# 8x8 triangular inverses by substitution on compact data, in place of doublings of 128x128 products

## The chip, the cores and the metric

The kernel runs on one core of a Trainium2 chip. The metric is the device time of one execution in microseconds; a plain number is the median of several executions. All arithmetic is fp32.

## What is computed

A batch of 64 vectors passes through three parts, each added to the last.

```python
h = tok(x)                                   # einsum('bg,egp->bep', x, weight * mask) + bias; b 64, e 16, p 128, g 5000
h = h + attn(layernorm(h))                   # input projection, two fast-weight layers with a feed-forward between
h = h + ffn(layernorm(h))                    # product-key experts: 8 heads, top 8 of 128x128, 64 table rows a token

def delta_rule(q, k, v, beta):               # in each fast-weight layer, over the 16 positions of a sequence
    def step(W, inp):
        qt, kt, vt, bt = inp
        wk = einsum('bhde,bhe->bhd', W, kt)
        W = W + einsum('bhd,bhe->bhde', bt * (vt - wk), kt)
        return W, einsum('bhde,bhe->bhd', W, qt)
```

The recurrence over 16 positions is a unit triangular system for each sequence and head: the new values solve (1 + strictly lower part of beta * K K^T) z = beta * v. The kernel solves it in two 8-position halves: inverses of the 8x8 diagonal blocks, the 8x8 block off the diagonal, and the inverses again. This case changes how the inverses of the 8x8 blocks are made.

## The kernel before, in words

The 1,024 tokens (64 sequences of 16) are 8 tiles of 128 tokens. First the expert weights stream in (L253 to L259), are masked on VectorE (L556) and multiplied on TensorE (L961). Then the 8 tiles go through a software pipeline that is written out by hand: each engine has a function `step(f, m, t, c, d)`, in which up to five tiles are in five stages. `f` is in the first fast-weight layer (l = 0), `m` in the feed-forward and at the start of the second layer, `t` ends the second layer (l = 1) and makes the expert scores, `c` picks experts and takes its table rows, `d` ends its sums. The calls are `step(0, None, ...)`, `step(1, 0, ...)`, `step(2, 1, 0, ...)`, `step(3, 2, 1, 0, ...)`, a hardware loop of four full steps, `step(None, 7, 6, 5, 4)`, `step(None, None, 7, 6, 5)`, and an end for the last tiles (L906 to L938 on VectorE). Nothing reorders the work: each engine runs its list, and semaphores hold an instruction until its input is there.

GpSimd does one thing (L276 to L300): for each tile it copies the 64 row numbers of `idx_now` (L283) as soon as VectorE has written them (`idx_ready`, L721, the end of `pair_numbers`), and then issues 64 indirect DMAs (L291), each of one table row per token. They count on `got[0]` to `got[7]`, eight a counter. VectorE's `dot(experts, c, 0..5)` (L739, L742) waits for the first six counters inside the step; parts 6 and 7 of the same tile are taken in the next step, as `d`. So the row numbers of the next tile come after `dot(experts, c, 5)`, the end of that step, and the head of the next one on VectorE: layer norms (L805), `move_scores` and `move_outs` of tile `t`, `pair_tops`, `move_masked`, `project`, `end_feed`, a layer norm, and `pair_numbers` (L826).

The solve of a tile and layer works on 8 matrices of 128x128 (one a head, 16 tokens of a sequence form a block on the diagonal), as two halves of four heads. `scores` (L1016) makes U = K K^T scaled and S = K Q^T; ScalarE moves U (`move(..., P_U, u_raw, 0)`, L365); VectorE takes the 1x1-off-diagonal part into `t2t` by a predicated copy (L649), the 8x8 off-diagonal part into `u8` (L650), and S under its mask into `s_m` (L656). Then the inverse doubles from 1 to 2 to 4 to 8: `turn_blocks` (L1040), `blocks_2`, `blocks_4`, `blocks_4_off`, `blocks_8` (all L1022) on TensorE, `move` of P_T2, P_T4, P_T4T and P_T8T on ScalarE (L365), `move_masked` of P_A2 and P_A4 on VectorE (L662). `solve_first`, `solve_off` and `solve_last` apply it to the right side; `outputs` (L1089) follows. TensorE's records count each fp32 matmul twice, so a set of four heads of one `multiply` shows as x8.

Of the kernel before, what the change touches and what calls it, by code (L numbers as in the profile page):

```python
# [39 lines left out]
K = 8  # L40
# [24 lines left out]
(P_U, P_S, P_T2, P_A2, P_T4, P_T4T, P_A4, P_T8T, P_Y, P_W, P_Z) = range(1, 12)  # L65
PRODUCTS = 11

(V_T2T, V_U8, V_S, V_A2, V_A4, V_R) = range(1, 7)
MOVED_V = 6
(C_U, C_T2, C_T4, C_T4T, C_T8T, C_Y, C_Z) = range(1, 8)  # L70
MOVED_C = 7
# [7 lines left out]
def build(nc, weight, x_t, mask, packed, bias, rows, fconst, iconst, table, h_dram, out):  # L79
    with ExitStack() as ctx:  # L80
# [10 lines left out]
        fc_sb = sb("fc_sb", [P, 3 * P + K])  # L91
        ic_sb = sb("ic_sb", [P, 3 * P], I32)
# [11 lines left out]
        ident = fc_sb[:, 0:P]  # L104
        mask_u8 = fc_sb[:, P:2 * P]
        mask_s = fc_sb[:, 2 * P:3 * P]
        iota8 = fc_sb[:, 3 * P:3 * P + K]
        m1t, m2, m4 = (ic_sb[:, P * n:P * (n + 1)] for n in range(3))
# [40 lines left out]
        u_raw, u8, s_m = halves("u_raw"), halves("u8"), halves("s_m")  # L149
        t2, t2t, a2, a4 = halves("t2_"), halves("t2t_"), halves("a2_"), halves("a4_")  # L150
        t4, t4t, t8t = halves("t4_"), halves("t4t_"), halves("t8t_")
# [34 lines left out]
        def bank(n, lo=0, hi=512):  # L186
# [3 lines left out]
        SOLVE = ((3, 4), (5, 6))  # L190
# [29 lines left out]
                                     for name in ("product", "moved_v", "moved_c"))  # L220
        scores_used = sem("scores_used")
# [82 lines left out]
        def _(act):  # L304
            act.wait_ge(w_used, RING)
            act.dma_start(fc_sb[:, :], fconst).then_inc(consts_landed, 16)
            act.dma_start(ic_sb[:, :], iconst).then_inc(consts_landed, 16)
# [5 lines left out]
            act.wait_ge(consts_landed, 16 * (3 + P // S))  # L313
# [87 lines left out]
            def step(f, m, t, c, d):  # L401


                if t is not None:
                    move(t, 1, P_U, u_raw, 0)
# [5 lines left out]
                if t is not None:  # L411
                    move(t, 1, P_T2, t2, 0, halves=(0,))
                if f is not None:
                    move_norm(f, 0)
                if t is not None:
                    move(t, 1, P_T2, t2, 0, halves=(1,))
# [4 lines left out]
                if t is not None:  # L421
                    move(t, 1, P_T4, t4, 1)
                    move(t, 1, P_T4T, t4t, 0)
# [6 lines left out]
                if t is not None:  # L430
                    move(t, 1, P_T8T, t8t, 0)
# [12 lines left out]
                if f is not None:  # L444
                    move(f, 0, P_U, u_raw, 0)
# [894 lines left out]
```

## Time and profile before

| what | value |
|---|---|
| median of 3 runs (lowest, highest) | 1055.95 us (1051.37, 1056.11) |
| the profiled execution: its own time | 1058.27 us |
| its span, first to last instruction | 1056.5 us |
| mean granted TensorE clock | 0.88 of full |
| busy: PE, DVE, ACT, POOL | 763.1, 652.4, 446.0, 495.9 us |

The profile page is one profiled execution. Its chain of work that ended last is followed backward from the last instruction; "issue" there is time for which the profile shows no wait. In timeline rows the bracket at the end is the idle time of the engine just before, and who ended it. The granted clock is that of TensorE: 1.00 is 2.4 GHz and 0.50 is 1.2 GHz.

### The profile page before, as it was taken

Reading aid. Unit: us, or ns where it says so; the run is one execution under the profiler, and the core shown is the slowest. Engines: PE = TensorE matmul, PEld = TensorE weight load, DVE = VectorE, ACT = ScalarE, POOL = GpSimd, SP = SyncE. Lnnn points to the kernel's source line nnn. Section 1 sums busy time; section 2 is a strip of 40 time slices with the busy share of each in tenths; the row PEclk is TensorE's granted clock in tenths of the full one; section 3 lists DMA queues with packets and bytes.
Section 4 is the critical chain, followed back from the end, with each engine's and each line's share of the span. In section 5 each row is a group of like instructions: output and inputs, shape, how many; then the busy total and the mean of one; then the engine's idle time right before and its main releaser. Section 6 shows DMA issues by size and latency. Waiting matters only on the chain.

```text
span 1056.5 us, 16623 instructions
## 1 busy us (share of the span) xinstructions
PE 763.1 (72%) x5048; PEld 615.3 (58%) x5048; DVE 652.4 (62%) x2877; ACT 446.0 (42%) x1540; POOL 495.9 (47%) x524
## 2 busy tenths in 40 slices
PE   3777739598888878896989799888977558515224
PEld 1111118386777768795878688677967457414214
DVE  3778743346567767785777677687776656534122
ACT  0000014345553655556476556635583453323123
POOL 0000000000002776677377657737776777777773
PEclk9999968789999998998899899988998869857667
DMA  9999840000000333333133323313333333333332
GB/s 344 370 373 373 294 149 2 0 1 2 1 2 21 105 105 92 86 108 100 50 105 107 90 60 107 104 51 100 107 106 86 107 106 100 108 102 102 105 105 60
DMA packets 55599, 118.66 MB, mean 112 GB/s; under 512 B 9056, under 2 KB 38376, under 8 KB 55144
## 3 DMA queue, kind: packets, MB, share of 16 engines
q0 software_dynamic: 24576, 67.14, 22.0%
q1 hardware_dynamic: 29976, 46.38, 12.6%
q10 hardware_dynamic: 976, 4.35, 1.1%
q8 instruction: 26, 0.43, 0.2%
q14 instruction: 45, 0.37, 0.1%
HBM read 116.78 MB, written 1.05 MB: 112 GB/s over the span
## 4 chain that ended last, share of the span: by engine, by line
POOL 35%; PE 19%; issue 15%; DVE 14%; DMA 11%; ACT 4%; DVEq 0%; POOLq 0%; SPq 0%; PEldq 0%; ACTq 0%; PEld 0%
POOL ring L291 35%; DMA ring<-weight 8%; PE ps L1022 8%; ACT eqk L342 2%; DVE ring L556 2%; DMA ring<-table,idx_now 2%; PE ps L1136 2%; DVE rs L597 1%; PE ps L961 1%; PE ps L1016 1%; DVE rs L600 1%; DVE mask_mem L742 1%; PE ps L984 1%; PE ps L987 1%; DVE u L650 1%
## 5 line engine op out<-in xcount | busy, mean ns | idle before, releaser
L291 POOL DMA_INDIRECT ring<-table,idx_now x512 | 493.8, 964 | 160.8 <-issue 152.7
L1136 PE MATMUL ps<-ring,mask_mem 128*128 128x128 f32 x1024 | 151.6, 311 | 123.2 <-ACT mask_mem L398 121.8
L1136 PEld LDWEIGHTS ps<-ring,mask_mem 128*128 128x128 f32 x1024 | 143.0, 224 | 130.0 <-ACT mask_mem L398 109.4
L742 DVE SCALAR_TENSOR_TENSOR mask_mem<-ring,q_now 128x128 f32<-128x128 f32 x512 | 114.1, 287 | 125.1 <-DMA ring<-table,idx_now 124.9
L283 POOL COPY idx_now<-idx_all 128x64 uint32 (+1 forms) x8 | 1.9, 236 | 385.9 <-DVE idx_all L721 385.6
L398 ACT ACTIVATE mask_mem<-fc_sb,val 128x128 f32<-128x128 f32 x512 | 155.4, 405 | 9.1 <-DVE val L760 7.5
L556 DVE TENSOR_TENSOR ring<-ring,mask_mem 128x1024 f32<-128x1024 f32 x78 | 90.9, 1221 | 24.3 <-DMA ring<-weight 24.3
L961 PE MATMUL ps<-ring,x_mem 128*64 128x512 f32 x312 | 87.0, 649 | 25.7 <-DVE ring L556 23.1
L342 ACT ACTIVATE eqk<-ps,nmax 128x64 f32<-128x64 f32 x256 | 76.4, 342 | 12.2 <-DVE nmax L609 12.2
L961 PEld LDWEIGHTS ps<-ring,x_mem 128*64 128x64 f32 x312 | 17.1, 141 | 96.3 <-DVE ring L556 92.6
L365 ACT ACTIVATE t<-ps 128x512 f32<-128x512 f32 x64 | 37.2, 596 | 83.1 <-PE ps L1022 53.4
L390 ACT ACTIVATE th<-g_ 128x16 f32<-128x16 f32 (+1 forms) x33 | 7.2, 219 | 152.6 <-DVE g_ L752 152.5
L662 DVE COPY_PREDICATED a<-ic_sb,ps 128x512 f32<-128x512 int32 x64 | 45.6, 729 | 40.2 <-PE ps L1022 38.3
L1022 PE MATMUL ps<-t,u_raw 128*128 128x128 f32 x512 | 66.1, 284 | 2.0 <-ACT t L365 2.0
L1022 PEld LDWEIGHTS ps<-t,u_raw 128*128 128x128 f32 x512 | 62.7, 200 | 4.1 <-ACT t L365 4.1
L1022 PEld LDWEIGHTS ps<-rhs_v,t8t 128*128 128x128 f32 x512 | 60.2, 191 | 3.4 <-issue 1.9
L1022 PE MATMUL ps<-rhs_v,t8t 128*128 128x64 f32 x512 | 62.1, 274 | 0.0
L342 ACT ACTIVATION_READ_ACCUMULATOR eqk<-ps,nmax 128x1 f32 x256 | 60.1, 235 | 0.0
L317 ACT ACT_TABLE_LOAD x1 | 1.3, 1283 | 129.7 <-PEq L967 129.7
L609 DVE TENSOR_REDUCE nmax<-ps 128x8 f32<-128x512 f32 x32 | 22.1, 689 | 34.7 <-PE ps L992 25.9
L742 DVE DVE_READ_ACCUMULATOR mask_mem<-ring,q_now 128x1 f32 x512 | 41.6, 81 | 0.0
L365 ACT ACTIVATE t8t<-ps 128x512 f32<-128x512 f32 x32 | 19.1, 597 | 48.8 <-PE ps L1022 48.8
(139 smaller groups left out, 1393.7 us busy)
## 6 DMA issues: line engine op xcount, KB each, us to landing
ring<-weight SPq DMA_DIRECT2D x26, 1536.0 KB, 12.2
ring<-table,idx_now POOLq DMA_INDIRECT x512, 2.8
mats<-packed ACTq DMA_DIRECT2D x1, 2820.0 KB, 9.4
mask_mem<-mask SPq DMA_DIRECT2D x1, 2496.0 KB
x_mem<-x_t SPq DMA_DIRECT2D x1, 1248.0 KB
mats<-packed ACTq DMA_DIRECT2D x1, 845.0 KB, 7.4
h_dram<-h_cols SPq DMA_DIRECT2D x2, 256.0 KB, 3.2
h_tok<-h_dram SPq DMA_DIRECT2D x1, 512.0 KB, 4.0
```

The source lines that it names most:

```text
L291: pool.indirect_dma_start(out=rows_got[:, s, :], out_offset=None, in_=table, in_offset=bass.IndirectOffsetOnAxis(ap=idx_now[:, n, s:s + 1] ...
L342: nc.scalar.activation(eqk[:, j, :], bank((KB, QB)[n], D * h, D * (h + 1)), ACT.Exp, bias=nmax[:, j:j + 1], accum_out=esum[:, j:j + 1]).th ...
L365: nc.scalar.activation(dst[f][:, :, :], bank(SOLVE[f][n], 0, H // 2 * width), ACT.Copy).then_inc(moved_c[l][f], 1)
L398: last = nc.scalar.activation(diag[:, m % 2, k, :], ident, ACT.Copy, scale=val[:, s:s + 1])
L556: v.tensor_tensor(w, w, m.unsqueeze(1).broadcast_to([P, S // 2, P]), ALU.mult).then_inc(masked, 1)
L597: line.did(v.scalar_tensor_tensor(rs2, rs, var2, rs, ALU.mult, ALU.mult))
L609: v.tensor_reduce(nmax[:, j:j + H], bank((KB, QB)[n]).rearrange("p (j d) -> p j d", d=D), AX.X, ALU.max, negate=True).then_inc(nmax_ready[ ...
L662: v.copy_predicated(dst[f][:, :, :], masks(m), four(f, n)).then_inc(moved_v[l][f], 1)
L742: line.did(v.scalar_tensor_tensor(prod[:, k, :], rows_got[:, s, 0:P], 1.0, q_now[:, :], ALU.mult, ALU.mult, accum_out=xd[:, s - CS * c:s - ...
L961: last = nc.tensor.matmul(summed(half, j), x_mem[:, B * c:B * (c + 1)], w[:, S // 4 * j:S // 4 * (j + 1), k, :], start=False, stop=(c == G ...
L1022: last = mm(bank(SOLVE[g][n], w * i, w * (i + 1)), lhs[:, i, :], rhs[:, i, :], start=True, stop=True)
L1136: last = mm(bank(UP, 0, P), diag[:, m % 2, k, :], rows_got[:, s, P:2 * P], start=(s == 0), stop=(s == SLOTS - 1))
```

## The change

The inverse of each 8x8 block is no longer doubled up from 128x128 products. It is computed as compact data, 8 numbers for each token and head, by forward substitution over rows.

- ScalarE, `move_slabs`: of U in PSUM only the four 32x32 squares on the diagonal are moved, for all 8 heads at once, into `slabs` (four ACTIVATEs of 32x256). The banks of `SOLVE` are renumbered so that U of both halves lies in adjacent banks. The moves of u_raw, T2, T4, T4T and T8T go (10 ACTIVATEs of 128x512 a solve).
- VectorE, `pick_near`: a multiply by `own_slab` and a sum over 4 give `near`, the token's own 8 columns (128x64). `move_far` is the old L650. The four predicated copies L649 and L662 a half, six a solve in all, go.
- TensorE, `select_rows`: seven matmuls with constant selection matrices spread row k of each 8x8 block to all its 8 tokens; in place of `turn_blocks`, `blocks_2`, `blocks_4`, `blocks_4_off` and `blocks_8` (48 matmuls a solve).
- VectorE, `substitute`: for each of 7 rows a multiply (row in PSUM by a broadcast column of `inv`) and an add, each of the 14 held until the one before it is done. `spread_inverse`: two 128x512 multiplies by `own_block` put `inv` on the diagonal of `t8t`.
- All of `pick_near`, `substitute` and `spread_inverse` stands at one place of a step, between `move_outs` of the first half and what came behind `move_outs` of the second: ahead of `pair_tops(c)` for layer 1, ahead of `dot(experts, c, 0)` for layer 0.
- The constants: `iconst` (192 KB) goes and `fconst` grows from 128x392 to 128x1344 fp32. At set-up one copy takes the place of six.

```diff
+            def move_slabs(t, l):
+                for f in range(2):
+                    act.wait_ge(product[l][f], at(t, PRODUCTS, P_U))
+                act.nop(nofuse=True)
+                u = ps[:, 512 * SOLVE[0][0]:512 * (SOLVE[1][0] + 1)].rearrange("p (h q) -> p h q", h=H)
+                for r in range(SLABS):
+                    rows = slice(SLAB * r, SLAB * (r + 1))
+                    nc.scalar.activation(slabs[rows, :, :], u[rows, :, rows], ACT.Copy).then_inc(slabs_moved[l], 1)
...
+            def pick_near(line, t, l):
+                dve.wait_ge(slabs_moved[l], at(t, SLABS, SLABS))
+                line.did(v.tensor_tensor(owned[:, :, :], slabs[:, :, :],
+                                         own_slab.unsqueeze(1).broadcast_to([P, H, SLAB]), ALU.mult))
+                line.settle()
+                v.tensor_reduce(near[:, :, :], owned[:, :, :].rearrange("p h (c i) -> p h i c", i=N8), AX.X,
+                                ALU.add).then_inc(near_ready[l], 1)
+            def substitute(line, t, l):
+                for k in range(ROWS):
+                    n = N8 - 1 - k
+                    if k in (0, FIRST_ROWS):
+                        dve.wait_ge(rows_ready[l], at(t, 2, 1 if k == 0 else 2))
+                    row = row_bank(k, ROW_AT[k], ROW_AT[k] + H * n).rearrange("p (h i) -> p h i", h=H)
+                    line.did(v.tensor_tensor(grown[:, :, k + 1:N8], row,
+                                             inv[:, :, k:k + 1].broadcast_to([P, H, n]), ALU.mult))
+                    line.settle()
+                    before = inv[:, :, k + 1:N8] if k else id8[:, 1:N8].unsqueeze(1).broadcast_to([P, H, n])
+                    line.did(v.tensor_tensor(inv[:, :, k + 1:N8], grown[:, :, k + 1:N8], before, ALU.add))
+                    line.settle()
+            def spread_inverse(t, l):
+                for f in range(2):
+                    heads = inv[:, H // 2 * f:H // 2 * (f + 1), :]
+                    v.tensor_tensor(t8t[f][:, :, :].rearrange("p h (c i) -> p h c i", i=N8),
+                                    heads.unsqueeze(2).broadcast_to([P, H // 2, P // N8, N8]),
+                                    own_block.unsqueeze(1).unsqueeze(3).broadcast_to([P, H // 2, P // N8, N8]),
+                                    ALU.mult).then_inc(moved_v[l][f], 1)
...
                 if t is not None:
-                    move_scores(t, 1)
-                    move_outs(t, 1)
+                    move_outs(t, 1, halves=(0,))
+                    pick_near(second, t, 1)
+                    move_far(t, 1)
+                    move_outs(t, 1, halves=(1,))
+                    substitute(second, t, 1)
+                    spread_inverse(t, 1)
                 if c is not None:
                     pair_tops(c)
-                if t is not None:
-                    move_masked(t, 1, P_A2, a2, 0, m2, halves=(0,))
...
+            def select_rows(t, l):
+                pe.wait_ge(near_ready[l], at(t, 1, 1))
+                pe.wait_ge(moved_v[l][0], at(t, MOVED_V, V_U8))
+                for k in range(ROWS):
+                    if k == FIRST_ROWS:
+                        pe.wait_ge(moved_v[l][1], at(t, MOVED_V, V_U8_SECOND))
+                    last = mm(row_bank(k, ROW_AT[k], ROW_AT[k + 1]), select[:, k, :], near[:, :, k + 1:N8],
+                              start=True, stop=True)
+                    if k in (FIRST_ROWS - 1, ROWS - 1):
+                        last.then_inc(rows_ready[l], 1)
```

The order on VectorE in the loop's step, from the masked scores to the second input of the feed-forward (REGISTER_ALU and ISA rows are register work and waits). Before, around `pair_tops` (`a_0` and `a_1` are the two halves of a2):

```order
400 L694 MAX top<-mask_mem 128x8 x8
401 L533 REGISTER_ALU
402 L696 TENSOR_TENSOR shifted<-top 128x64
403 L699 MAX_INDEX topi<-top,mask_mem 128x8 x8
...
411 L662 COPY_PREDICATED a_0<-ic_sb,ps 128x512
412 L815 TENSOR_TENSOR mask_mem<-mask_mem,rows_sb 128x128
413 L533 REGISTER_ALU
414 L662 COPY_PREDICATED a_1<-ic_sb,ps 128x512
415 L784 REGISTER_ALU
416 L785 TENSOR_TENSOR xs<-ps,rows_sb 128x128
```

Now, at the same place, up to the first instruction of `pair_tops` (L724):

```order
450 L698 TENSOR_TENSOR s_m<-ps,fc_sb 128x512
451 L664 ISA
452 L665 TENSOR_TENSOR owned<-slabs,fc_sb 128x256
453 L547 ISA
454 L668 TENSOR_REDUCE near<-owned 128x64
455 L660 TENSOR_TENSOR u<-ps,fc_sb 128x512 x2
456 L698 TENSOR_TENSOR s_m<-ps,fc_sb 128x512
457 L676 ISA
458 L678 TENSOR_TENSOR grown<-ps,inv 128x8x7
...
485 L682 TENSOR_TENSOR inv<-grown,inv 128x8
486 L547 REGISTER_ALU
487 L689 TENSOR_TENSOR t8t<-inv,fc_sb 128x512 x2
488 L724 TENSOR_TENSOR mask_mem<-best 128x512
```

The predicated copies behind `pair_tops` are gone, and the whole substitution (14 instructions, rows 458 to 485) and its spreading stand ahead of it.

On TensorE in the same step, now (`near` is the compact U, `fc_sb` the selection matrices; L1118 is `feed_in`, L1124 `feed_out`, L1150 `up`):

```order
182 L1074 MATMUL ps<-near,fc_sb 128x56
183 L1074 MATMUL ps<-near,fc_sb 128x48
184 L1073 REGISTER_ALU
185 L1074 MATMUL ps<-near,fc_sb 128x40
...
189 L1074 MATMUL ps<-near,fc_sb 128x8
190 L1118 MATMUL ps<-mask_mem,mats 128x128 x4
191 L1010 MATMUL ps<-mats,normed_ft 128x128
192 L1147 REGISTER_ALU
193 L1150 MATMUL ps<-ring,mask_mem 128x128 x8
```

The seven small matmuls stand where `turn_blocks` stood, and the `blocks` sets that stood behind L1118, L1124 and L1150 are gone.

## Rows read from the trace of the kernel before

**Rows 1.** Page: engines' busy time, and the DMA rate in 40 slices of the span

```profile
PE 763.1 (72%) x5048; PEld 615.3 (58%) x5048; DVE 652.4 (62%) x2877; ACT 446.0 (42%) x1540; POOL 495.9 (47%) x524
GB/s 344 370 373 373 294 149 2 0 1 2 1 2 21 105 105 92 86 108 100 50 105 107 90 60 107 104 51 100 107 106 86 107 106 100 108 102 102 105 105 60
```

**Rows 2.** POOL: its waits (total, times, longest), its gathers, its copies of row numbers

```profile
POOL idx_now L283 <- DVE idx_all L721: 385.6, 6, 335.1
L291 POOL DMA_INDIRECT ring<-table,idx_now x512 | 493.8, 964 | 160.8 <-issue 152.7 <-POOL idx_now L283 7.2 <-PE ps L1136 0.6
335.60 0.24 POOL L283 COPY idx_now<-idx_all 128x64 uint32<-128x64 uint32 x1 [335.14 <-DVE idx_all L721]
425.25 0.23 POOL L283 COPY idx_now<-idx_all 128x64 uint32<-128x64 uint32 x1 [7.70 <-DVE idx_all L721]
520.50 0.23 POOL L283 COPY idx_now<-idx_all 128x64 uint32 x1 [12.63 <-DVE idx_all L721]
...
797.10 0.23 POOL L283 COPY idx_now<-idx_all 128x64 uint32 x1 [3.54 <-DVE idx_all L721]
879.23 0.23 POOL L283 COPY idx_now<-idx_all 128x64 uint32 x1 [0.22 <-issue]
```

**Rows 3.** Timeline of DVE, one loop step: last dot part, then the head

```profile
489.17 0.29 DVE L742 SCALAR_TENSOR_TENSOR mask_mem<-ring,q_now 128x128 f32<-128x128 f32 x1 [3.76 <-DMA ring<-table,idx_now]
...
501.36 0.72 DVE L649 COPY_PREDICATED t2t<-ic_sb,ps 128x512 f32<-128x512 int32 x1
501.98 0.68 DVE L650 TENSOR_TENSOR u<-ps,fc_sb 128x512 f32<-128x512 f32 x1
...
509.62 0.74 DVE L662 COPY_PREDICATED a<-ic_sb,ps 128x512 f32<-128x512 int32 x1 [0.19 <-DVE posf L705]
510.25 0.27 DVE L815 TENSOR_TENSOR mask_mem<-mask_mem,rows_sb 128x128 f32<-128x128 f32 x1
510.65 0.73 DVE L662 COPY_PREDICATED a<-ic_sb,ps 128x512 f32<-128x512 int32 x1
511.28 0.27 DVE L785 TENSOR_TENSOR xs<-ps,rows_sb 128x128 f32<-128x128 f32 x1
512.24 0.29 DVE L796 TENSOR_TENSOR mask_mem<-mask_mem,ps 128x128 f32<-128x128 f32 x1 [0.69 <-PE ps L1110]
```

**Rows 4.** Groups by line: short instructions of VectorE, and ScalarE's 128x256 move (busy us, mean ns)

```profile
L621 DVE TENSOR_TENSOR rb<-beta,rsum 128x8 f32<-128x8 f32 x16 | 2.7, 169 | 0.6
L696 DVE TENSOR_TENSOR shifted<-top 128x64 f32<-128x64 f32 x8 | 1.8, 226 | 0.3
L668 DVE TENSOR_TENSOR rhs_v<-ps,rhs_v 128x256 f32<-128x256 f32 x32 | 13.1, 422 | 38.2 <-PE ps L1022 38.2
L365 ACT ACTIVATE y<-ps 128x256 f32<-128x256 f32 x64 | 24.1, 415 | 21.4 <-PE ps L1022 21.4
```

**Rows 5.** Timeline of PE, first tile, layer 0: S, and `solve_first` behind the doublings

```profile
165.44 2.55 PE L1016 MATMUL ps<-eq_t,h_cols 128*128 128x256 f32 x8
178.74 1.96 PE L1022 MATMUL ps<-rhs_v,t8t 128*128 128x64 f32 x16
```

**Rows 6.** Windows: busy time of PE, PEld, DVE, ACT, POOL, then PEclk, DMA

```profile
170.00:174.00 4.00, 4.00 (x36) 3.81 (x35) 1.47 (x2) 0.60 (x1) 0.00 (x0) 1.00 0.00 0
192.00:196.00 4.00, 3.40 (x13) 2.74 (x13) 0.77 (x4) 1.21 (x5) 0.00 (x0) 0.50 0.00 0
490.00:521.00 31.00, 24.13 (x155) 21.77 (x153) 23.09 (x101) 14.02 (x41) 14.04 (x15) 0.78 0.22 65
```

**Rows 7.** Timelines of PE and DVE in the third step (f = 2, t = 0)

```profile
260.60 0.27 PE L975 MATMUL ps<-fc_sb,normed_f 128*128 128x128 f32 x1
...
281.74 0.72 DVE L649 COPY_PREDICATED t2t<-ic_sb,ps 128x512 f32<-128x512 int32 x1
...
289.68 0.89 DVE L678 MAX8 best<-ps 128x8 f32<-128x128 f32 x4 [0.81 <-PE ps L1127]
...
291.75 0.87 DVE L678 MAX8 best<-ps 128x8 f32<-128x128 f32 x4
...
303.07 1.08 PE L984 MATMUL ps<-mats,mask_mem 128*128 128x512 f32 x2
```

More of the change, by code:

```diff
@@ L62 @@
 EARLY = OFF["out0"]
[L65 to L71, printed above, removed]
+(P_U, P_S, P_Y, P_W, P_Z) = range(1, 6)
+PRODUCTS = 5
+(V_S, V_U8, V_T8T, V_R) = range(1, 5)
+(V_U8_SECOND, V_S_SECOND) = range(1, 3)
+MOVED_V = 4
+(C_Y, C_Z) = range(1, 3)
+MOVED_C = 2
+N8 = 8
+SLABS = 4
+SLAB = P // SLABS
+ROWS = N8 - 1
+FIRST_ROWS = 2
+ROW_AT = [H * (N8 * k - k * (k + 1) // 2) for k in range(N8)]
 NORMS = 5
@@ L76, with build @@
 SP = SLOTS // PARTS
-def build(nc, weight, x_t, mask, packed, bias, rows, fconst, iconst, table, h_dram, out):
+def build(nc, weight, x_t, mask, packed, bias, rows, fconst, table, h_dram, out):
     with ExitStack() as ctx:
@@ L147, in halves @@
             return [sb(f"{name}{g}", [P, H // 2, width]) for g in range(2)]
-        u_raw, u8, s_m = halves("u_raw"), halves("u8"), halves("s_m")
-        t2, t2t, a2, a4 = halves("t2_"), halves("t2t_"), halves("a2_"), halves("a4_")
-        t4, t4t, t8t = halves("t4_"), halves("t4t_"), halves("t8t_")
+        u8, s_m, t8t = halves("u8"), halves("s_m"), halves("t8t_")
+        slabs = sb("slabs", [P, H, SLAB])
+        owned = sb("owned", [P, H, SLAB])
+        near = sb("near", [P, H, N8])
+        grown = sb("grown", [P, H, N8])
+        inv = sb("inv", [P, H, N8])
         y = halves("y", D)
@@ L220, in build @@
                                      for name in ("product", "moved_v", "moved_c"))
+        slabs_moved, near_ready, rows_ready = ([sem(f"{name}{n}") for n in range(2)]
+                                               for name in ("slabs_moved", "near_ready", "rows_ready"))
         scores_used = sem("scores_used")
@@ L656, in move_outs @@
                     v.tensor_tensor(s_m[f][:, :, :], four(f, 1), masks(mask_s), ALU.mult).then_inc(moved_v[l][f], 1)
-            def move_masked(t, l, p, dst, n, m, halves=(0, 1)):
-                for f in halves:
-                    dve.wait_ge(product[l][f], at(t, PRODUCTS, p))
-                    hold()
-                    v.copy_predicated(dst[f][:, :, :], masks(m), four(f, n)).then_inc(moved_v[l][f], 1)
             def add_right(t, l, halves=(0, 1)):
@@ L816, in step @@
                     middle.settle()
-                if t is not None:
-                    move_masked(t, 1, P_A2, a2, 0, m2, halves=(1,))
                 if f is not None:
@@ L855, in step @@
                 if f is not None:
-                    move_scores(f, 0)
                     move_outs(f, 0, halves=(0,))
+                    pick_near(first, f, 0)
+                    move_far(f, 0)
+                    move_outs(f, 0, halves=(1,))
+                    substitute(first, f, 0)
+                    spread_inverse(f, 0)
                 if c is not None:
                     dot(experts, c, 0)
-                if f is not None:
-                    move_outs(f, 0, halves=(1,))
-                if c is not None:
                     dot(experts, c, 1)
                     cube(experts, 0)
-                if f is not None:
-                    move_masked(f, 0, P_A2, a2, 0, m2)
                 if c is not None:
@@ L1198, in step @@
                 if t is not None:
-                    blocks_8(t, 1)
                     solve_first(t, 1)
@@ L1319 @@
     assert packed.shape == (P, PACKED)
-    fconst, iconst = constants()
+    fconst = constants()
     arrays = {
```

116 lines of the change are left out of this document (33 added, 83 removed).

## The prediction

> **What bounds the kernel now.** I read the page first, then who GpSimd waits for, then the timelines of VectorE, TensorE and ScalarE around each of those waits. No engine is full: TensorE is busy 763.1 us, VectorE 652.4, GpSimd 495.9 [rows 1]. The reader should see a chain with three parts in [rows 2]. Until 335.60 GpSimd has nothing to do: the weights stream in, and the first tile goes through both layers alone or nearly so. Then 8 tiles of gathers follow, at (493.8 + 152.7) / 512 = 1.26 us each, 80.8 us a tile, 82 with the copy. Between them lie five waits for VectorE's row numbers, together 385.6 - 335.1 = 50.5 us: 7.70, 12.63 in the first full loop step (the other two alike), 3.54 at 797.10. From 879.23 on there is none: the last two tiles run at GpSimd's own pace, and the end follows them at a fixed distance.
>
> So two things carry the time. The **ramp** is what happens before 335.60. The **head** of a step on VectorE is what happens between the sixth `dot` part and the next row numbers: in a loop step VectorE stands 3.76 us for that part at 489.17 and hands over numbers just before 520.50 [rows 2, 3]. Everything else in a step (the whole layer-0 solve of tile f, the back half of the layer-1 solve) lies beside the gathers and has those 3.76 us to spare.
>
> **What the change takes and adds in the ramp.** Four solves are exposed there.
>
> Tile 0, layer 0, alone. Before, `solve_first` starts at 178.74 [rows 5]. Now: U of both halves is done at about 165.6, when S begins [rows 5]. ScalarE moves four slabs of 256 columns, 0.42 us each alone [rows 4] and less when overlapped, 1.4 in all: 167.0. VectorE then does `move_outs` of half 0 (0.6, the spacing of such instructions: 501.36 to 501.98 [rows 3]), `owned` (0.42 plus its wait, [rows 4]) and the reduction (0.35 to 0.42), 0.8 together, two `move_far` (1.2), `move_outs` (0.6). The seven selections run behind the last three: 14 records at 1.96 / 16 = 0.12 us [rows 5], the first four behind the first `move_far`. Then 14 dependent instructions of 56 to 8 elements. By [rows 4] one of 8 elements takes 0.17 and one of 64 takes 0.23; with 0.03 for each held start I take 0.20 to 0.26, 0.23 on average, **3.2 us for the 14**. The first spread takes 0.6. Sum: 167.0 + 0.6 + 0.8 + 1.2 + 0.6 + 3.2 + 0.6 = 174.0, against 178.74: 4.7 us earlier, if TensorE runs as fast as before.
>
> It may not. The granted clock is 1.00 while the doublings run and 0.50 behind a layer norm in which TensorE only waits [rows 6]. The change takes just the work that kept TensorE busy ahead of `solve_first`, and leaves 3 us in which it has nothing. `solve_first`, `solve_off` and `solve_last` take 1.8 us each at 2.4 GHz; if the first of them and a part of the second run at 1.2 GHz, that costs 1.5 to 2.3. I take 3.2 us of gain for this solve, between 2.3 and 4.7. TensorE: Matmul & The Clock Gate, in the Trainium skill (Part 1), says the same in its own terms: the slow clock is the default, and activity releases it; by that rule alone the gain would be at the low end each time.
>
> Tile 1, layer 0 (second step) has the same shape: 3.2 us (2.3 to 4.7).
>
> Tile 0, layer 1 (third step, first half). Here the solve hardly bounds: what waits is `turn_norm` of tile f on TensorE at 260.60 [rows 7], behind `blocks_4_off`. Now VectorE's layer norm is later instead (the head below), and TensorE idles ahead of it. Gain 0.7 (0 to 2.5, the upper end if `blocks_8`, 1.8 us, also leaves the path at full clock).
>
> Tile 2, layer 0 (third step, second half). TensorE reached `keys_values(m, 1)` at 303.07 [rows 7] through all doublings. Now VectorE is late next: from 281.74, 7.7 us to the end of the spreading, 0.4 for `res`, four `key_tops` at 291.75 - 289.68 = 2.07 us, 298.1. Gain 4.6 (3.5 to 4.9).
>
> Ramp: 3.2 + 3.2 + 0.7 + 4.6 = **-11.7 us** (-8.3 to -16.8). Against it stand larger constants: 128x1344 fp32 are 672 KB in place of 196 + 192, 284 KB more at 373 GB/s [rows 1] while the weights stream: **+0.8**. The five copies saved at set-up lie beside the first tile's trip through memory: nothing.
>
> **What it does to the head.** VectorE is nearly without gaps there, so instructions count one by one. Removed: two L649 (0.62 each), two L662, one with a 0.19 us wait (0.82 and 0.63) [rows 3]: 2.7. Added: `owned` and the reduction 0.8, the 14 at 3.2, two spreads 1.25: 5.3. **+2.6 us a head**, and this is where the change moves work onto the path: before, the doublings of the layer-1 solve went on in TensorE and ScalarE beside `pair_tops`; now the whole inverse stands ahead of it. The wait of 0.69 us for `feed_out` [rows 3] goes in the loop steps, since VectorE asks later: +1.9 there. At the low clock (0.78 on average over that stretch, [rows 6]) the last five selections, 10 records, take 2.4 us behind the second `move_far`, against 1.6 of cover (`move_outs` and four of the 14): with the transit some 0.5 more wait in each of the three loop heads.
>
> Heads: tiles 0, 1 and 5, 2.6 each; tiles 2, 3, 4, 2.4 each; tile 6, whose numbers came just as GpSimd was free (0.22 idle [rows 2]) and whose head has no norms to cover the slabs, but two waits for TensorE that go, 2.0; tile 7 has no solve. **+17.0 us.**
>
> The unknown price in it is that of the 14. No row has a product of PSUM with a broadcast in steps of 8 elements. From below: 0.17 as for 8 elements [rows 4], 2.4 us, which is 0.8 less a head, 5.6 in all. From above: 0.30 each, nearer to the 0.42 of 256 elements, is 1.0 more a head, 7 in all. I take 0.23, because the size (32 on average) lies between the two nearest rows. Seven of the 14 read PSUM, but L785 (from PSUM) and L815 (from SBUF) both take 0.27 [rows 3], so I add nothing. The Trainium skill differs: VectorE: DVE Perf Modes, in its section on the TRN2 errata, gives 58 cycles and the elements for SBUF but 120 for PSUM, that is 65 ns more for each of the 49 such products, an estimate of 3.2 us for all heads; here the row decides.
>
> What leaves ScalarE (ten 128x512 moves a solve) and the second halves of the steps lies beside the gathers: nothing. It is covered by the 3.76 us and by `dot` waiting for the gathers.
>
> **Sum.** -11.7 + 0.8 + 17.0 = +6.1 us against the profiled execution's 1058.27, which is 2.3 above the median of the runs. On the median: 1055.95 + 6.1 = **1062.0 us**, 0.6% slower. A measurement of this kernel tells about 0.5%, 5.3 us, from no change.
>
> **Rivals.**
> - *The clock holds.* TensorE has enough to do in the ramp to stay at 2.4 GHz. Then the ramp gives 16.8, the loop heads lose no 0.5: -16.8 + 0.8 + 15.5 = -0.5, 1055.5. For it: the third step is dense. Against it: 0.50 at 192 us behind a short idle stretch [rows 6]. 0.22.
> - *Cheap small instructions and a held clock* (the other side). If the 14 start at 0.17 us, each head costs 1.8, with a held clock the ramp gives 0.8 more in each of four solves: -20.0 + 0.8 + 9.9 = -9.3, 1046.7. It decides at 14 instructions under about 2.7 us together with a clock of 1.00 in the ramp. For it: L621 [rows 4]. Against it: held starts, and 56 elements are not 8. 0.13.
> - *Strided data are slow.* The reduction sums elements 8 apart and the products write segments in steps of 8; if that makes each of the 14 take 0.30 us and doubles the reduction, a head costs 1.4 more and the ramp gives 5.6 less: +6.1 + 9.8 + 5.6 = +21.5, 1077.5. No row shows such a reading. SBUF — State Buffer, in the Trainium skill (Door 1), says that an access to a new 16-byte line pays, which would hit the reduction; no row here shows it. 0.12.
> - *The saving is not there at all*, because the second half of a step is what bounds the loop: excluded by the 3.76 us.
>
> **How the numbers follow.** My own case 0.53, with 1055 to 1068 as its range, of which 0.15 falls within 0.5% of no change. Faster by over 0.5%: 0.13 + 0.02. Within: 0.20 + 0.15 = 0.35. Slower: 0.38 + 0.12 = 0.50. The range reaches from 1049 (the held clock with somewhat cheap instructions) to 1070 (my case with its bounds); left out are most of the two outer rivals.
>
> **What would show it.** The first copy of row numbers at about 327 to 330 (335.60 + 0.8 - 11.7 + 2.6 = 327.3) in place of 335.60; `solve_first` of the first tile at 174; the 14 at 3.2 us; loop waits of GpSimd at 15.0 in place of 12.63, 10.3 in place of 7.70, about 6 in place of 3.54, and a new one of 2 at tile 6; granted clock at 0.50 behind the first substitutions. The prediction is wrong if the loop waits don't grow, or if the first copy comes before 322 or after 332.

## The result and the profile after

| | before | after |
|---|---|---|
| median | 1056.03 us (4 runs) | 1084.45 us (4 runs, 1083.91 to 1086.34) |
| ratio, 95% interval | | 1.0281, 1.0247 to 1.0314 |
| profiled execution, span | 1058.27, 1056.5 us | 1084.18, 1082.4 us |
| mean granted TensorE clock | 0.88 | 0.78 |

Slower, as forecast, but by 28 us where 6 were forecast. From the page after, the busy time of the engines and the granted clock in 40 slices; then the clock of the page before:

```profile
PE 700.2 (65%) x3864; PEld 542.4 (50%) x3864; DVE 667.7 (62%) x3064; ACT 381.3 (35%) x1444; POOL 493.6 (46%) x524
PEclk9999956576966969888798788879886866856655
```

```profile
PEclk9999968789999998998899899988998869857667
```

TensorE has 63 us less to do and ScalarE 65 less; it bought nothing. In slices 6 to 10 (135 to 271 us) the clock is at 5, 6, 5, 7 and 6 tenths; before, it was at 6, 8, 7, 8 and 9 there. Where the time is, GpSimd's copies of the row numbers tell, from its timeline (answers to [rows 2]):

```profile
345.96 0.23 POOL L302 COPY idx_now<-idx_all 128x64 uint32<-128x64 uint32 x1 [345.50 <-DVE idx_all L757]
438.22 0.23 POOL L302 COPY idx_now<-idx_all 128x64 uint32<-128x64 uint32 x1 [10.19 <-DVE idx_all L757]
534.42 0.30 POOL L302 COPY idx_now<-idx_all 128x64 uint32 x1 [14.64 <-DVE idx_all L757]
...
816.78 0.35 POOL L302 COPY idx_now<-idx_all 128x64 uint32 x1 [8.79 <-DVE idx_all L757]
905.43 0.35 POOL L302 COPY idx_now<-idx_all 128x64 uint32 x1 [6.89 <-DVE idx_all L757]
987.43 0.24 POOL L302 COPY idx_now<-idx_all 128x64 uint32 x1
```

Subtract neighbours and the span falls into a ramp, seven distances and a tail. This is the measure that the rest uses, since a wait alone also moves with GpSimd's own pace:

| us | first copy (tile 0) | distances, up to the copies of tiles 1 to 7 | tail |
|---|---|---|---|
| before | 335.60 | 89.65, 95.25, 95.28, 95.59, 85.73, 82.13, 82.35 | 94.9 |
| after | 345.96 | 92.26, 96.20, 96.16, 95.46, 90.74, 88.65, 82.00 | 95.0 |
| difference | +10.4 | +2.6, +1.0, +0.9, -0.1, +5.0, +6.5, -0.4: +15.5 | 0.0 |

Together +25.9 us, all of the difference of the spans. Forecast were -8.3 for the first copy and +14.4 for the distances. (The forecast's +17.0 is for seven heads; the 2.6 of tile 0 lie ahead of the first copy and are in the -8.3.)

**The ramp.** TensorE and windows of the first tile's solve in layer 0 (answers to [rows 5] and [rows 6]; the columns are those of the rows before):

```profile
170.21 1.79 PE L1074 MATMUL ps<-near,fc_sb 128*128 128x56 f32 x14 [1.58 <-DVE u L660]
175.09 3.68 PE L1053 MATMUL ps<-rhs_v,t8t 128*128 128x64 f32 x16 [3.09 <-DVE t8t L689]
178.56 3.62 PE L1053 MATMUL ps<-y,u 128*128 128x64 f32 x16
```

```profile
175.00:186.00 11.00, 10.91 (x52) 10.79 (x54) 1.48 (x4) 1.52 (x4) 0.00 (x0) 0.50 0.00 0
186.00:200.00 14.00, 8.01 (x40) 6.68 (x38) 4.41 (x27) 2.37 (x8) 0.00 (x0) 0.50 0.00 0
226.00:240.00 14.00, 12.47 (x52) 10.40 (x52) 3.68 (x10) 3.73 (x20) 0.00 (x0) 0.54 0.00 0
300.00:320.00 20.00, 19.11 (x84) 14.87 (x85) 7.72 (x29) 7.63 (x39) 0.00 (x0) 0.57 0.00 0
```

Two of the same windows in the kernel before:

```profile
175.00:186.00 11.00, 10.40 (x97) 9.74 (x95) 2.31 (x4) 3.93 (x9) 0.00 (x0) 1.00 0.00 1
226.00:240.00 14.00, 13.92 (x111) 11.69 (x110) 4.43 (x11) 7.01 (x32) 0.00 (x0) 1.00 0.01 1
```

The reader should see that the inverse itself is as fast as forecast: `solve_first` starts at 175.09 instead of 178.74, although the tile starts 1.1 us later (its first `turn_norm` is at 146.47 instead of 145.36), so 4.8 us earlier by the tile's own time. But behind the 3.09 us in which TensorE stood, every set takes 3.6 to 3.7 us instead of 1.96, and the granted clock stays at 0.50 (1.2 GHz) for the whole 11 us, where it was 1.00, and through the norms behind them, where it was 0.76. The three sets end the lead: the outputs start at 185.52 instead of 184.20. The same happens behind the substitutions of the second and third step (0.54 from 226 us and 0.57 from 300 us; 1.00 in both windows before).

**The head of a step.** VectorE, groups by line and shape (busy us, mean ns, idle before), and the head of tile 6's numbers in VectorE's and TensorE's timelines:

```profile
L668 DVE TENSOR_REDUCE near<-owned 128x64 f32<-128x256 f32 x16 | 9.7, 604 | 0.5
L665 DVE TENSOR_TENSOR owned<-slabs,fc_sb 128x256 f32<-128x256 f32 x16 | 6.7, 416 | 0.8 <-ACT slabs L394 0.6
L682 DVE TENSOR_TENSOR inv<-grown,fc_sb 128x56 f32<-128x56 f32 x16 | 3.5, 222 | 0.5
L678 DVE TENSOR_TENSOR grown<-ps,inv 128x56 f32<-128x56 f32 x16 | 3.4, 212 | 11.9 <-PE ps L1074 11.9
L678 DVE TENSOR_TENSOR grown<-ps,inv 128x8 f32<-128x8 f32 x16 | 2.8, 173 | 0.6
```

```profile
886.60 0.68 DVE L698 TENSOR_TENSOR s_m<-ps,fc_sb 128x512 f32<-128x512 f32 x1
891.19 0.22 DVE L678 TENSOR_TENSOR grown<-ps,inv 128x56 f32<-128x56 f32 x1 [3.90 <-PE ps L1074]
```

```profile
886.92 3.79 PE L1150 MATMUL ps<-ring,mask_mem 128*128 128x128 f32 x16 [5.13 <-ACT mask_mem L426]
890.50 1.74 PE L1074 MATMUL ps<-near,fc_sb 128*128 128x56 f32 x14
```

The small instructions cost what was forecast (173 to 222 ns; the 14 in 3.2 us by their starts from 171.18 to 174.34). The wait of 3.90 us is new. VectorE needs the selections (L1074), these stand on TensorE behind `up(d, 3)` (L1150), and that waits 5.13 us for ScalarE's diagonals, which come behind the slabs. At tile 5 the same costs 2.33 and 0.49 us. TensorE waited in this place before too, for diagonals behind the move of U (two ACTIVATEs in 1.09 us; the four slabs take 1.57):

```profile
866.53 3.65 PE L1136 MATMUL ps<-ring,mask_mem 128*128 128x128 f32 x16 [3.48 <-ACT mask_mem L398]
```

But then VectorE wanted nothing of TensorE before `pair_tops`, and went on. What is new is that VectorE's list now stops for what is queued there.

### The profile page after: what moved, and what is told of

Same layout as the page of the kernel before. It is cut to its first block, busy times and chain, and to the rows that moved or that the text cites. A ratio compares the mean times of both kernels' runs of the same rounds, so it can differ in the third digit from the quotient of the medians.

```text
span 1082.4 us, 14311 instructions
## 1 busy us (share of the span) xinstructions
PE 700.2 (65%) x3864; PEld 542.4 (50%) x3864; DVE 667.7 (62%) x3064; ACT 381.3 (35%) x1444; POOL 493.6 (46%) x524
## 4 chain that ended last, share of the span: by engine, by line
POOL 36%; DVE 19%; issue 16%; PE 14%; DMA 11%; ACT 3%; POOLq 0%; DVEq 0%; SPq 0%; PEldq 0%; ACTq 0%; PEld 0%
POOL ring L310 36%; DMA ring<-weight 8%; PE ps L1053 3%; DMA ring<-table,idx_now 2%; DVE ring L570 2%; PE ps L1074 2%; PE ps L992 1%; PE ps L1150 1%; ACT eqk L360 1%; DVE mask_mem L778 1%; DVE rs L610 1%; DVE inv L682 1%; DVE topi L735 1%; DVE grown L678 1%; DVE mask_mem L752 1%
## 5 line engine op out<-in xcount | busy, mean ns | idle before, releaser
L1150 PE MATMUL ps<-ring,mask_mem 128*128 128x128 f32 x1024 | 178.2, 348 | 168.9 <-ACT mask_mem L426 138.4
L1150 PEld LDWEIGHTS ps<-ring,mask_mem 128*128 128x128 f32 x1024 | 168.9, 259 | 176.4 <-ACT mask_mem L426 153.2
L992 PE MATMUL ps<-ring,x_mem 128*64 128x512 f32 x312 | 87.9, 662 | 25.7 <-DVE ring L570 23.5
L1053 PEld LDWEIGHTS ps<-rhs_v,t8t 128*128 128x128 f32 x512 | 74.6, 228 | 28.5 <-DVE rhs_v L704 13.0
L1053 PE MATMUL ps<-rhs_v,t8t 128*128 128x64 f32 x512 | 75.6, 311 | 17.9 <-DVE rhs_v L704 11.7
L383 ACT ACTIVATE y<-ps 128x256 f32<-128x256 f32 x64 | 24.0, 410 | 113.0 <-PE ps L1053 112.9
L1074 PE MATMUL ps<-near,fc_sb 128*128 128x56 f32 (+6 forms) x224 | 32.0, 294 | 11.3 <-DVE u L660 11.3
L1074 PEld LDWEIGHTS ps<-near,fc_sb 128*128 128x128 f32 x224 | 31.5, 220 | 13.8 <-DVE near L668 7.6
L1006 PE MATMUL ps<-fc_sb,normed_f 128*128 128x128 f32 x16 | 6.6, 415 | 48.0 <-DVE normed_f L616 48.0
L1047 PE MATMUL ps<-ekc_t,h_cols 128*128 128x256 f32 x128 | 34.6, 417 | 3.7 <-ACT ekc_t L371 3.7
```

The source lines that it names most:

```text
L383: nc.scalar.activation(dst[f][:, :, :], bank(SOLVE[f][n], 0, H // 2 * width), ACT.Copy).then_inc(moved_c[l][f], 1)
L992: last = nc.tensor.matmul(summed(half, j), x_mem[:, B * c:B * (c + 1)], w[:, S // 4 * j:S // 4 * (j + 1), k, :], start=False, stop=(c == G ...
L1047: last = mm(bank(SOLVE[g][n], 2 * P * i, 2 * P * (i + 1)), ek_t[:, pair, :], rhs[:, pair, :, :].rearrange("p f q -> p (f q)"), start=True, ...
L1053: last = mm(bank(SOLVE[g][n], w * i, w * (i + 1)), lhs[:, i, :], rhs[:, i, :], start=True, stop=True)
L1074: last = mm(row_bank(k, ROW_AT[k], ROW_AT[k + 1]), select[:, k, :], near[:, :, k + 1:N8], start=True, stop=True)
L1150: last = mm(bank(UP, 0, P), diag[:, m % 2, k, :], rows_got[:, s, P:2 * P], start=(s == 0), stop=(s == SLOTS - 1))
```

## The experiments

Theory 1: the ramp is long because TensorE, without the doublings, falls to 1.2 GHz and stays there. Theory 2: the heads are long by VectorE's added work and by the selections' place in TensorE's queue. The rival to both is that small, strided, dependent instructions are dearer than they look.

**e1_fill_ramp**: products that nobody reads, where the doublings stood.

```diff
+            def fill(t, n):
+                if isinstance(t, int) and t < 3:
+                    for i in range(n):
+                        mm(bank(UP, P * (1 + i % 3), P * (2 + i % 3)), ident, ident, start=True, stop=True)
...
                 if f is not None:
+                    fill(f, 8)
                     select_rows(f, 0)
+                    fill(f, 8)
```

> The changed kernel, with unused 128x128 products of the identity (40 to 24 a solve, no waits of their own) at the places on TensorE where the doublings stood, for tiles 0 to 2 alone. Theory 1 (TensorE's clock fell in the ramp because the doublings no longer fill it): granted clock back to 1.00 from 175 to 190 us, the x16 sets of the solve at 2.0 us instead of 3.6, the first copy of row numbers at 328 to 334 instead of 345.96, the whole 12 to 18 us shorter than the changed kernel, 1067 to 1072. Rival (the small dependent instructions of VectorE and their starts hold up the ramp, the clock is a by-product): the first copy stays at 344 or later, the whole at 1083 or more.

Measured: 1070.56 us, 1.0132 (1.0102 to 1.0161) of before, where the changed kernel has 1.0281. First copy:

```profile
332.26 0.23 POOL L302 COPY idx_now<-idx_all 128x64 uint32<-128x64 uint32 x1 [331.80 <-DVE idx_all L757]
```

```profile
169.25 1.79 PE L1074 MATMUL ps<-near,fc_sb 128*128 128x56 f32 x14
170.89 3.82 PE L1083 MATMUL ps<-fc_sb 128*128 128x128 f32 x32
174.54 1.90 PE L1053 MATMUL ps<-rhs_v,t8t 128*128 128x64 f32 x16
176.28 1.95 PE L1053 MATMUL ps<-y,u 128*128 128x64 f32 x16
```

```profile
175.00:186.00 11.00, 7.37 (x69) 6.71 (x68) 3.00 (x17) 2.13 (x5) 0.00 (x0) 0.97 0.01 1
```

The timeline shows the gap filled (L1083) and the solve's sets back at 1.9 us; the clock is 0.97. Work without a use takes 13.7 us off the first copy, and the whole falls by 14. Theory 1 holds, with all else as in the changed kernel. The gaps in the layer norms are left as they were: from 186 to 200 us the clock is 0.50 in this run too.

**e5_fill_all**: the same for every tile, the unused products in a bank that is dead at that point; in layer 0 the 16 products around the selections all stand behind them.

> The changed kernel, with the unused products (40 or 24 a solve) for every tile, also in the loop. If TensorE's clock costs only in the ramp (theory 1): as with tiles 0 to 2 alone, 1068 to 1073, GpSimd's waits in the loop still 13.5 to 14.5, because VectorE sets the head. If it costs in the loop too: these waits fall under 12.5 and the whole under 1066. If the extra products hold up TensorE in the loop: waits over 15.5, the whole 1075 or more.

Measured: 1073.01 us, 1.0155 (1.0133 to 1.0177), first copy 331.12, distances in the loop 95.77, 95.58, 95.04 against 95.61, 95.59, 95.55 with the ramp alone. The granted clock from 425 to 710 us is 0.91 against 0.85. In the loop the clock costs nothing that the row numbers wait for.

**e7_three_rows**: fewer rows of the substitution.

```diff
-                for k in range(ROWS):
+                for k in range(FIRST_ROWS + 1):
```

> The changed kernel, in which the substitution leaves out rows 3 to 6 of seven, so 8 of its 14 instructions (the inverses are then incomplete). This prices the small instructions: 8 at 0.20 to 0.25 us are 1.6 to 2.0 us a head and a solve. Expected: GpSimd's waits in the loop 14.6 to about 12.8, seven heads 13 us and the ramp 6 to 7 us less: 1064 to 1067. If the small instructions were the cause of the loss in the ramp, the ramp would give over 12 us and the first copy of row numbers would come before 334; under theory 1 (the clock) it comes at 338 to 340.

Measured: 1070.58 us, 1.0131 (1.01 to 1.0163), first copy at 335.27. Neither expectation was met: the ramp gives 10.7 where 6 to 7 were expected, the seven distances 3.2 together where 13 were expected. In the ramp the clock is still 0.50 from 175 to 200 and from 226 to 240, but 0.77 from 260 to 270 (0.53 in the changed kernel) and 0.86 from 300 to 320 (0.57): shorter gaps save their own length, and then some of the slow stretches behind them too. So this run does not price the small instructions alone. For the heads, the timelines say why: at tile 6 VectorE does 1.7 us less and waits 1.2 longer, 4.18 and 1.14 us for the selections instead of 3.90 and 0.20; in the loop 1.08 us of the kind told of under the empty instructions came back.

**e2_select_first**: the selections ahead of `up(d, 3)`.

```diff
-                if d is not None:
-                    up(d, 3)
...
                 if t is not None:
                     select_rows(t, 1)
+                if d is not None:
+                    up(d, 3)
```

> The changed kernel, with select_rows ahead of up(d, 3) on TensorE in layer 1. Theory 2 (in the steps of tiles 5 and 6 the selections are queued behind up(d, 3), which waits for ScalarE's diagonals): VectorE's waits of 2.33 + 0.49 and 3.90 us in front of the substitution fall under 1 us each, GpSimd's waits 8.79 to about 6.5 and 6.89 to about 3.5, the whole 5 to 6 us shorter, about 1079. Rival (the low clock of the selections themselves makes the waits): they fall by under 1 us each, the whole stays within 2 us of 1084.

Measured: 1082.68 us, 1.0225 (1.0184 to 1.0266). The distances up to tiles 5 and 6 fall from 90.74 and 88.65 to 89.03 and 85.92, 4.4 us together, and in both heads one wait of 1.19 us is left, a little over the 1 us expected. Theory 2 holds for the place in the queue. The whole shows less of it: in this profile the first copy came 1.4 us later and the four distances ahead of tile 5 are 2.8 us longer. The intervals of this run and of the changed kernel overlap, so by total time the step is not shown.

**e3_subst_late**: the substitution of layer 1 behind the row numbers.

```diff
                     move_outs(t, 1, halves=(1,))
-                    substitute(second, t, 1)
-                    spread_inverse(t, 1)
...
                     pair_numbers(c)
+                if t is not None:
+                    substitute(second, t, 1)
+                    spread_inverse(t, 1)
```

> The changed kernel, with the substitution and its spreading in layer 1 moved behind the row numbers of the step. Theory 2 (what stands ahead of the row numbers on VectorE counts one by one): GpSimd's waits in the loop fall from 14.6 to about 9.5, and the seven heads and the ramp give 5 us each at most: 1084 - 35 = 1049 if the back half of the step keeps its slack. Rival (the layer-1 solve is then late, add_right and what follows wait for it, and the sixth dot part comes later than its gathers): half of it comes back, about 1067. If the place in the order means nothing: 1084.

Measured: 1068.91 us, 1.0102 (1.0065 to 1.0138). The distances are 88.23, then 96.34, 97.60, 96.86 in the loop, then 88.24, 82.01. Outside the loop the head gives back 2.5 to 6.6 us each (tile 6 in full); inside it gives nothing, as the rival said. VectorE in a loop step, up to the sixth dot part:

```profile
487.52 0.42 DVE L704 TENSOR_TENSOR rhs_v<-ps,rhs_v 128x256 f32<-128x256 f32 x1 [1.31 <-PE ps L1054]
...
493.06 0.69 DVE L622 TENSOR_REDUCE nmax<-ps 128x8 f32<-128x512 f32 x1 [3.04 <-PE ps L1024]
...
499.23 0.29 DVE L778 SCALAR_TENSOR_TENSOR mask_mem<-ring,q_now 128x128 f32<-128x128 f32 x1
```

The dot part (last row) starts without a wait for its gathers, where the kernel before stood 3.76 us for them [rows 3] and the changed one 5.29. The slack is used up: by the moved work itself (3.2 us for the 14 and 1.25 for the spreading) and by longer waits for TensorE (3.04 at L1024, where the changed kernel has 2.02; 1.31 at L1054, where it has none). From this part to the copy it is 28.7 us instead of 32.7, so the head did get shorter; the late solve took it away on the other side. That half of it comes back in the whole is what the rival expected (about 1067).

**e6_late_fill_all**: e5, e2 and e3 in one.

> The run before this one with, besides, the substitution of layer 1 behind the row numbers, and select_rows ahead of up(d, 3). Moving the substitution alone left the waits in the loop at 14.7 to 15.8. If it was TensorE's low clock in the back half of the step that took the gain away: waits in the loop of about 10, the whole at 1040 to 1046. If it is the order (the late layer-1 solve holds up what is queued behind it on TensorE, at any clock): waits in the loop of 14 or more, the whole at 1053 to 1058.

Measured: 1066.55 us, 1.0084 (1.0044 to 1.0124), distances in the loop 96.63, 97.82, 96.59 at a granted clock of 0.92 in the loop, where e3 had 0.79. It is the order and not the clock that holds the loop there. The waits (15 to 16 us) are as expected for that case; the whole is 9 us over the 1053 to 1058 expected with them.

**e4_contig**: `owned` written in the order in which the sum reads it.

```diff
-                line.did(v.tensor_tensor(owned[:, :, :], slabs[:, :, :],
+                line.did(v.tensor_tensor(owned[:, :, :].rearrange("p h (i c) -> p h c i", i=N8),
```

> The changed kernel, with owned written in the order of the sum, so that the reduction reads neighbours instead of numbers 8 apart. If the distance costs: the reduction at about 420 ns instead of 604, and the multiply ahead of it, which now writes apart, not over 450; a head 0.2 us shorter, the whole 1 to 2 us shorter. If it is the four-fold shape and not the distance: 604 stays, and the whole stays.

Measured: 1084.51 us, 1.0257 (1.0227 to 1.0286), no difference. The groups by line:

```profile
L665 DVE TENSOR_TENSOR owned<-slabs,fc_sb 128x256 f32<-128x256 f32 x16 | 9.8, 611 | 0.8 <-ACT slabs L394 0.6
L670 DVE TENSOR_REDUCE near<-owned 128x64 f32<-128x256 f32 x16 | 6.7, 420 | 0.5
```

Reading numbers 8 apart costs 604 ns for 256, reading neighbours 420; but the multiply that now writes 4 apart takes 611 instead of 416, where at most 450 were expected. The distance costs 0.19 us on whichever side it stands.

**e9_before_nops, e11_after_nops**: empty instructions on VectorE ahead of the loop, 12 in the kernel before, 16 in the changed one.

> The kernel before, with 12 empty instructions on VectorE ahead of the loop. Before, VectorE stands at each turn of the loop 3.37 to 3.69 us ahead of the first layer norm and 1.60 to 1.64 us more between its second and third instruction, and no semaphore is late there; in the changed kernel only 3.08 to 3.23 are left. If that is the place of the code (instructions that have not arrived), 12 instructions more ahead of it move or remove the second stretch: 1.6 less in each of three turns, GpSimd's waits 12.6 to about 11, the whole 3 to 5 us shorter. If it is something that the step's work brings with it, it stays at 1.6 and the whole stays at 1057.

> The changed kernel, with 16 empty instructions on VectorE ahead of the loop. If the place of the code decides over the second stretch: one of 1.1 to 1.6 us appears within the first 20 instructions of the loop's step, as in the run with eight instructions fewer (1.08 to 1.14), the loop's waits grow from 14.6 to about 15.7 and the whole to 1087 to 1089. If not: 1084 and no stretch but the first.

Measured: 1056.86 us, 1.0014 (0.9997 to 1.003), and 1085.58 us, 1.0299 (1.0269 to 1.0328). In VectorE's timeline of e9, and then of e11, the stretches without a releaser at the first turn of the loop:

```profile
492.63 0.29 DVE L581 BATCH_NORM_STATS2 stats<-mask_mem 128x6 f32<-128x128 f32 x1 [3.53 <-issue]
495.31 0.21 DVE L587 TENSOR_SCALAR var<-mv 128x1 f32<-128x1 f32 x2 [1.85 <-issue]
```

```profile
507.80 0.29 DVE L594 BATCH_NORM_STATS2 stats<-mask_mem 128x6 f32<-128x128 f32 x1 [3.13 <-issue]
```

The second stretch stays in the kernel before (1.85, 1.55, 1.87 us in the three turns) and stays away from the changed one. So it is real and belongs to the program of the step, but the place of the code as tried here does not decide it. What does stays open.

**e8_combined and e10_before_fill**: everything that had helped, and its control. e8 is the changed kernel with the unused products of e1, more of them in the first steps (10 ahead of `turn_norm(m, 2)`, 6 ahead of `turn_norm(f, 1)`, 4 ahead of `turn_keys` and `turn_rest`), the order of e2, and that of e3 in the two steps behind the loop and the one ahead of it. e10 is the kernel before with only those additional products.

> Unused products for tiles 0 to 2, also in the gaps ahead of turn_norm, turn_keys and turn_rest of the first steps; select_rows ahead of up(d, 3); the substitution of layer 1 behind the row numbers only in the steps outside the loop that pick experts. If gains add: the first copy at 323 to 328, waits 10.2 to about 5.5 (tile 1), 8.8 to about 5 (tile 5), 6.9 to 0 (tile 6), the loop at 14 as before: 1044 to 1052, faster than both kernels. If a gain in the ramp is bought twice (later products held up by the unused ones): first copy at 332 or later, 1056 or more.

> The kernel before, with the unused products only in the gaps ahead of turn_norm, turn_keys and turn_rest of the first steps (where its own clock fell to 0.50 to 0.76, from 186 to 215 us). A control for the combined version (1052.78, first copy at 323.33): if its gain comes from the clock in these gaps alone, the kernel before gets as much, first copy at 329 to 331, 1051 to 1053. If the substitution is worth something by itself once the clock is held, the kernel before stays 1 us or more behind the combined version, and its first copy 5 us or more.

Measured: e8 1052.78 us, 0.9959 (0.9942 to 0.9976), first copy 323.33; e10 1053.85 us, 0.9983 (0.9964 to 1.0002), first copy 329.84. e8 is faster than both kernels, by 0.4% against the one before. Against the control no difference is shown: the intervals overlap, and of the two profiled executions the control's is the shorter (1052.07 against 1054.54 us). Its lead in the ramp is 6.5 us over the control (with the substitution of layer 1 moved behind the first row numbers), its distances in the loop are 97.08, 96.99, 96.20 against 93.67, 94.65, 95.14. With the clock better held in both (0.76 to 1.00 in every window read from 160 to 320 us), substitution wins the ramp and loses the heads.

**e13_layer0** draws the consequence: substitution in layer 0 alone, where it is not ahead of the row numbers; layer 1 doubles as before; products as in e8 for layer 0.

```diff
@@ VectorE, step @@
                 if t is not None:
                     move_scores(t, 1)
                     move_outs(t, 1)
...
                 if f is not None:
-                    move_scores(f, 0)
                     move_outs(f, 0, halves=(0,))
+                    pick_near(first, f, 0)
+                    move_far(f, 0)
+                    move_outs(f, 0, halves=(1,))
+                    substitute(first, f, 0)
+                    spread_inverse(f, 0)
```

> Substitution in layer 0 alone, where it does not stand ahead of the row numbers; layer 1 doubles as before; the unused products for tiles 0 to 2, also in the gaps of the first steps, hold the clock. If the two causes found are all (the clock in the ramp, the head of the step) the gain of the ramp stays and the head costs what it did before: first copy at 323 to 328, then the distances of the kernel before (89.65, 95.3, 85.7, 82.1), 1056 - (335.6 - 325.5) = 1044 to 1049, faster than the combined version by 4 to 8 us. If the back half of the step suffers from the substitution of layer 0 (at one place, ahead of dot 0), distances in the loop over 96 and 1050 or more.

Measured: **1042.48 us, 0.9882 (0.9852 to 0.9912)**, the fastest of all. Its copies:

```profile
323.16 0.23 POOL L307 COPY idx_now<-idx_all 128x64 uint32<-128x64 uint32 x1 [322.70 <-DVE idx_all L788]
412.05 0.23 POOL L307 COPY idx_now<-idx_all 128x64 uint32<-128x64 uint32 x1 [7.79 <-DVE idx_all L788]
504.37 0.23 POOL L307 COPY idx_now<-idx_all 128x64 uint32 x1 [10.96 <-DVE idx_all L788]
...
860.71 0.23 POOL L307 COPY idx_now<-idx_all 128x64 uint32 x1 [0.75 <-DVE idx_all L788]
```

First copy and small waits as expected. The distances in the loop are 92.32, 93.11, 93.65, 1.9 to 2.9 us under those of before, more than expected: in this step program, too, VectorE's second stretch of 1.6 us is absent. Against the control e10 the profiled span is 12.4 us shorter: 6.7 in the ramp and 5.8 in the distances, and three absent stretches of 1.7 us would be 5.1 of those. So about half of the gain over the control is what substitution in layer 0, with unused products around it, does to the ramp; the other half coincides with a stretch that no run here explains.

## Why the forecast was right in direction and wrong in size

By its own steps, against the difference of the profiled spans (25.9 us; forecast 6.1). The direction was right partly by luck: the heads were forecast and came as a loss of nearly the forecast size, but the ramp, forecast as a gain, was a loss too.

1. *Each inverse of layer 0 is ready 4.7 us earlier if TensorE runs as fast as before.* Right: 4.8 for the first tile by its own time, and 3.2 us for the 14 as forecast. (The sum's bound of -8.3 needs 2.4 for each of the first two solves; with the 2.3 given it is -8.1. Nothing hangs on it.)
2. *"If the first of them and a part of the second run at 1.2 GHz, that costs 1.5 to 2.3."* This is **the step that failed**. All three sets of the first solve ran at 1.2 GHz (5 us more), and so did what followed: the outputs, both projections, the next tile's keys, values and queries, the scores. The ramp was forecast at -10.9 with its constants (-8.3 with its head), the first copy measured +10.4. The error is 18.7 us; e1 takes back 13.7 with the clock alone, and the head of the third step was 21.35 us instead of 17.72, 1.0 more than forecast. The remaining 4.0 were not tried apart; in e1 the clock from 186 to 200 us was still 0.50, against 0.76 before. The Trainium skill, in TensorE: Matmul & The Clock Gate (Part 1), has the slow clock as the default; the traces agree and show what the forecast had not priced: the slow clock is paid not only on the next sets but on what follows them (0.50 instead of 0.76 from 186 to 200 us), and again behind the second and third substitution (0.54 and 0.57 instead of 1.00).
3. *Constants +0.8.* Right: the first `turn_norm` came 1.1 us later than in the kernel before (145.36), and 0.3 later than in e9 (146.15), whose program is the same up to there.
4. *Heads +17.0*, of which 14.4 fall behind the first copy. The sum was near (+15.5), by two errors that cancel. In the loop 2.4 each was forecast and 1.0, 0.9 and -0.1 measured: VectorE's own head, from the first layer norm to the numbers, grew by the forecast amount and more, from 22.6 us without the stretch at 498.16 to 25.7, but the unexplained stretch of 1.64 us vanished. (The removed 2.7 us rightly count two L649 and two L662; the description of the change says four such copies a half, and it is three, six a solve.) At tiles 5 and 6 the forecast was 2.6 and 2.0, measured 5.0 and 6.5. What was mis-sized is the wait for the selections: they stand behind `up(d, 3)`, and that behind ScalarE. The forecast costed them by TensorE's speed alone and never asked what they are queued behind; e2 takes 4.4 of the missing 6.9 us back.
5. *The reduction at 0.35 to 0.42 us.* It took 0.60, because it reads 8 apart (e4: 0.42 when it reads neighbours); 0.2 us a head. This much is true of the third rival; its other half, 0.30 us for each small instruction, is not, so its 1077.5, the nearest of the forecast times, is near by luck. PSUM as a source shows no cost here (L678 from PSUM 212 ns, L682 from SBUF 222 ns at the same size), so the row decided rightly. The estimate of 65 ns more, worked out from the cycle table of VectorE: DVE Perf Modes (the TRN2 errata) in the Trainium skill, does not show in this trace.
6. *Work taken off ScalarE and the back halves is worth nothing.* Right: VectorE's wait for the sixth dot part grew from 3.76 to 5.29 us, and the row numbers came no earlier. e3 shows the other side: that slack is all there is.

The rival "the clock holds" (1055.5, 0.22) had the right subject and the wrong sign. When it was made by hand (e1), the time was 1070.6 and not 1055.5: its first copy would by its own sum have been at 322 (335.6 + 0.8 - 16.8 + 2.6), and came at 332.26. Not all gaps were filled in e1, so this does not price a fully held clock.

A caution on single profiles: the ramp of the kernel before took 190.2 us from the first `turn_norm` to the first copy in one profile and 186.7 in e9, whose program is the same up to there; the clock from 200 to 215 us was 0.64 and 0.80. The changed kernel took 199.5, 199.5 (e4) and 199.2 (e11). So the ramp's difference is known only to about 3 us, and the profile of the kernel before has a long one; the medians are 28.4 us apart, the profiled spans 25.9.

## What to carry to other kernels

Before taking matmuls off TensorE in a stretch where it then waits, price what stands behind them at 1.2 GHz until a trace shows otherwise; the cheapest test is to put unused products in their place. Work that trades matmuls for a dependent chain on VectorE belongs where VectorE is not ahead of the value that the bottleneck waits for: the same substitution lost 2.8% in both layers and, with the clock held, won 1.2% in one. Holding the clock alone gave 0.2%, which is within the noise, and about half of the 1.2% is not traced to the place of the substitution. When a small instruction on one engine feeds another engine's chain, read what is queued ahead of it there.

## What the runs showed of the hardware

- Granted clock: after 1.58 us without a matmul, 1.8 us of selections and 3.09 us without a matmul it was 0.50 for the next 11 us although TensorE was busy for 10.91 of them. With the gaps filled by unused products it was 0.97.
- VectorE pays the distance between fp32 elements as reader and as writer alike: 256 elements in 416 ns (multiply) and 420 ns (sum) as neighbours, 604 when the sum reads 8 apart, 611 when the multiply writes 4 apart.
- At each turn of the loop VectorE stands 2.9 to 3.7 us with no semaphore late, and in some programs 1.1 to 1.9 us more a few instructions on. The second stretch came and went with the instructions of the step (before, e7, e9 and e10 have it; after, e1 to e6, e8, e11 and e13 do not) and did not react to 12 or 16 empty instructions ahead of the loop. At 1.6 us a turn its absence hides part of what the change costs there: the distances in the loop grew by 1.0, 0.9 and -0.1 us. Why it comes and goes is open.
